# Copying the last quad of attention values on VectorE in place of ScalarE

### What is the reference?

```python
def block(x, ctx, Wq, Wk, Wv, Wo, bo, w_gate, w_up, w_down):   # x (16, 256, 256), ctx (16, 256, 192)
    Q, K, V = (split_heads(a) for a in (layernorm(x) @ Wq, ctx @ Wk, ctx @ Wv))
    attn = softmax(einsum('bhnd,bhmd->bhnm', Q, K) * 16 ** -0.5)
    out = einsum('bhnm,bhmd->bhnd', attn, V)
    x = x + merge_heads(out) @ Wo + bo
    n = layernorm(x)
    gate, up = n @ (w_gate / 127).T, n @ (w_up / 127).T        # 768 hidden columns
    return x + (silu(gate) * up) @ (w_down / 127).T
```

### Which lines change?

The copy of the second batch's last quad leaves ScalarE's stream and goes to VectorE's, between the low part of the first batch's second norm and the first division of the second batch. Two engines now copy quads of that batch, so the last quad counts on a semaphore of its own, and `back` waits for three counts of `pv_copied` of that batch and for the new one.

```diff
@@ semaphores
-        pv_ready, pv_copied = sem("pv_ready"), sem("pv_copied")
+        pv_ready, pv_copied, last_pv_copied = sem("pv_ready"), sem("pv_copied"), sem("last_pv_copied")
@@ VectorE
+            def copy_last_pv():
+                dve.wait_ge(pv_ready, NB * QUADS)
+                nc.vector.tensor_copy(o_t[1][:, QUADS - 1, :], bank(PV_BANK[-1])[:, 0:N]).then_inc(last_pv_copied, 1)
+
...
             count_flags()
             first_xt_low_second()
+            copy_last_pv()
             for t in range(NT):
                 divide(1, t)
             hidden(0, 0)
@@ ScalarE
             copy_pv(QUADS + 2)
             nc.scalar.activation(table_out[:], eps[:], ACT.Silu)
-            copy_pv(QUADS + 3)
             gate_silu(0, 0)
@@ TensorE
             def back(b, t):
 
-                pe.wait_ge(pv_copied, QUADS * (b + 1))
+                pe.wait_ge(pv_copied, QUADS if b == 0 else 2 * QUADS - 1)
                 if b == 0 and t > 0:
                     pe.wait_ge(normed, t)
                 elif b > 0:
+                    pe.wait_ge(last_pv_copied, 1)
                     pe.wait_ge(pair_exp, STEPS)
```

### What did one profiled run look like?

One profiled execution on the slowest core, in us unless ns is written; L12 is line 12 of the kernel. 1 busy time (PEld: TensorE's weight loads), 2 busy tenths in 40 slices (PEclk: granted clock), 3 DMA queues, 4 the chain that ended last, 5 costly groups with the idle time before them and its releaser, 6 DMA issues.

```text
span 77.5 us, 1568 instructions; the slowest of 8 cores (76.6 to 77.5 us)
## 1 busy us (share of the span) xinstructions
PE 67.8 (88%) x587; PEld 46.0 (59%) x587; DVE 50.5 (65%) x113; ACT 40.4 (52%) x81; POOL 28.8 (37%) x39
## 2 busy tenths in 40 slices
PE   1999999979968999999998999978999699999700
PEld 1999978846723434335444643547889378888200
DVE  4425358652889888988999968333567962585710
ACT  0800352350447987888768858693533292456200
POOL 5933005401200039998999923000033754000000
PEclk9999999999999999999999999999999999999985
DMA  1889932334679502999300000000000000030022
GB/s 7 215 217 257 273 106 76 102 102 137 139 40 169 191 7 27 117 89 141 46 0 4 0 8 0 0 0 0 8 0 0 0 0 0 0 135 8 0 73 71
DMA packets 5672, 5.36 MB, mean 69 GB/s; under 512 B 544, under 2 KB 4768, under 8 KB 5664
## 3 DMA queue, kind: packets, MB, share of 16 engines
q1 hardware_dynamic: 4000, 3.48, 15.5%
q0 software_dynamic: 1328, 1.18, 14.6%
q10 hardware_dynamic: 336, 0.59, 2.8%
HBM read 4.33 MB, written 0.52 MB: 63 GB/s over the span
## 4 chain that ended last, share of the span: by engine, by line
PE 63%; DVE 16%; ACT 9%; issue 4%; POOL 2%; DVEq 0%; POOLq 0%; ACTq 0%
PE banks L894 9%; PE banks L916 8%; PE banks L754 7%; PE banks L826 7%; PE banks L908 6%; DVE neg_max L422 5%; PE banks L712 5%; PE banks L735 5%; PE banks L723 4%; PE banks L768 3%; PE banks L864 3%; DVE largest L434 2%; DVE xn L382 2%; ACT L674 2%; DVE stats L357 2%
## 5 line engine op out<-in xcount | busy, mean ns | idle before, releaser
L422 DVE TENSOR_REDUCE neg_max<-banks 128x2 f16<-128x512 f32 x32 | 20.5, 690 | 4.3 <-PE banks L754 4.2
L605 ACT ACTIVATE probs<-banks 128x1024 f32<-128x1024 f32 x16 | 16.3, 1019 | 0.5 <-PE banks L788 0.5
L754 PE MATMUL banks<-k_stack,q_stack 64*128 64x256 f16 x64 | 10.6, 273 | 1.6 <-DVE neg_max L422 1.0
L788 PE MATMUL banks<-q_aug,k_stack 64*128 64x256 f16 x64 | 10.6, 274 | 0.0
L599 ACT ACTIVATE q_aug<-banks 128x256 f16<-128x256 f32 x16 | 6.1, 383 | 8.2 <-PE banks L771 8.1
L894 PE MATMUL banks<-xt_h,w 128*128 128x256 f16 x48 | 9.2, 273 | 0.5 <-DVE xt_l L460 0.5
L826 PE MATMUL banks<-probs,v_pad 128*32 128x256 f32 x128 | 9.2, 387 | 0.0
L894 PE MATMUL banks<-xt_l,w 128*128 128x256 f16 x48 | 9.2, 273 | 0.0
L754 PEld LDWEIGHTS banks<-k_stack,q_stack 64*128 64x128 f16 x64 | 3.4, 94 | 9.0 <-DVE neg_max L422 7.2
L916 PE MATMUL banks<-ident 128*128 128x128 f32 x34 | 6.5, 379 | 1.7 <-POOL ones L267 1.7
L630 ACT ACTIVATE probs<-banks 128x256 f32<-128x256 f32 x12 | 4.5, 379 | 6.0 <-PE banks L894 6.0
(11 more groups left out here) (79 smaller groups left out, 109.4 us busy)
## 6 DMA issues: line engine op xcount, KB each, us to landing
x<-in_x SPq DMA_DIRECT2D x2, 256.0 KB, 6.1
out<-x SPq DMA_DIRECT2D x4, 128.0 KB, 2.4
ctx_f<-in_ctx_t ACTq DMA_DIRECT2D x2, 192.0 KB, 6.1
w<-in_wg POOLq DMA_DIRECT2D x1, 384.0 KB, 6.8
w<-in_wu POOLq DMA_DIRECT2D x1, 384.0 KB, 7.3
w<-in_wd POOLq DMA_DIRECT2D x1, 384.0 KB, 9.0
wq_f<-in_wq SPq DMA_DIRECT2D x1, 256.0 KB, 6.3
wo_f<-in_wo SPq DMA_DIRECT2D x1, 256.0 KB, 7.8
```

What stands on the lines that cost most here:

```text
L422: nc.vector.tensor_reduce(neg_max[s % NEG_MAXES][:, :, HALF * e], bank(MAX_BANK[e]).rearrange("q (h k) -> q h k", h=NT), AXX, ALU.max, neg ...
L605: nc.scalar.activation(probs[b][:, p].rearrange("k e j q -> k e (j q)"), banks[:, first:first + 2, :], ACT.Exp).then_inc(pair_exp, 1)
L754: last = nc.tensor.matmul(bank(MAX_BANK[e])[:, N * h:N * (h + 1)], q_stack[b][half(e), column(b, p), P * h:P * (h + 1)], k_stack[b][half(e ...
L788: last = nc.tensor.matmul(bank(SCORE_BANK[s % 2] + e)[:, N * k:N * (k + 1)], k_stack[b][half(e), column(b, p), P * k:P * (k + 1)], q_aug[s ...
```

### What were the times without the change?

| | |
|---|---|
| median of 3 runs | 79.79 us (79.54 to 79.82) |
| the profiled execution: time | 79.55 us |
| the profiled execution: span of its slowest core | 77.5 us (cores 76.6 to 77.5) |
| busy: TensorE, VectorE, ScalarE, GpSimd | 88%, 65%, 52%, 37% of the span |
| chain that ended last: TensorE, VectorE, ScalarE | 63%, 16%, 9% of the span |
| ScalarE's table load for Silu (line 674) | from 51.00 us, 1.28 us long |
| the activation on 128x2 elements behind it (line 674) | from 52.30 us, 0.20 us long |
| ScalarE's first Silu (line 630) | from 52.67 us, 0.38 us long |

### What happened to the run time?

The edit saved 0.6% of the run time.

The changed kernel took 0.994 of the time of the kernel before, with a 95% interval of 0.9923 to 0.9957: of 79.83 us, the median of the kernel before in the same comparison, that is 0.48 us less (0.34 to 0.61). The median of the changed kernel was 79.47 us; the ratio leaves out the few runs of 85 us and more, in which some cores had a lower granted clock (0.83 to 0.92 in those of the changed kernel), and the medians do not, so it is not their quotient.

What follows compares the result with a forecast made beforehand. The prediction took TensorE to set the pace where the change acts, waiting once for ScalarE's copy; removing that wait gave 79.79 - 0.38 = 79.41 us. It predicted 79.42 us, between 79.15 and 79.75 us.

Steps and rivals of the forecast that it cites:

- The gap on TensorE is worth 0.38 us: Between the first gate and up chunk and the transposes back: start at about 52.45 us instead of 52.83 us, 0.38 us gained.
- VectorE's copy costs about 0.4 us and hides: In VectorE's idle time from 51.50 to 53.52 us: the 128x256 copy ends near 51.9 us, delaying nothing on VectorE.
- All behind it moves up as a whole: Behind the transposes: division, projection, second batch's norm and feed-forward matmuls hang on TensorE and were expected to move forward together.
- ScalarE's saved 0.37 us brings nothing more, and the wait added on TensorE hides: ScalarE's first Silu waits for TensorE's matmuls anyway; the added wait, one instruction for each transposed tile, should hide.
- The strongest way to a slower end: Beside GpSimd's subtractions: two more VectorE instructions stretched by 0.3 us would end at about 80.0 us; slower had chance 0.05.
- The sum, 79.79 - 0.38 us: Whole kernel: the 0.38 us gap taken off 79.79 us gives 79.41 us, a gain of 0.48%.
- the forecast of 0.48: Whole kernel: 0.48% gain; chance 0.43 for faster by over 0.5%, 0.52 for within 0.5%.

### Why was the prediction nearly right, and which term it left out?

The main cause of the measured 0.48 us (0.34 to 0.61): TensorE used to stand between its first gate and up chunk (eight matmuls) and the transposes of the attention output until ScalarE, held up by a table load of 1.28 us, had copied the last quad; with the copy done early it does not. The start of the transposes moved from 1.27 to 0.89 us behind the first matmul of the chunk, and the stretch from that matmul to the last residual went from 21.58 to 21.16 us. That it is the moment and not the engine is shown from both sides: with the copy left on ScalarE, but ahead of the table load, the kernel took 0.995 of the time (0.9926 to 0.9975); with the copy on VectorE, but held back until after the table load, it took 1.0004 (0.9979 to 1.003).

- *The gap on TensorE is worth 0.38 us.* Right: 1.27 - 0.89 = 0.38 us. It was read from the matmuls' spacing, eight of them in 0.87 us, and not from the idle time of 0.22 us that the trace of the kernel before prints ahead of the transposes. That idle time counts from the modelled end of the last matmul, though the next could have started at the spacing of 0.11 us; with the wait gone, the transposes start while the matmuls' modelled ends still lie ahead.
- *VectorE's copy costs about 0.4 us and hides.* Right: it took 0.42 us and ended half a microsecond before the transposes' first weights are loaded. VectorE's idle time ahead of its first division fell from 2.02 to 1.25 us: the copy, whose row begins 0.08 us before the row ahead of it ends, took 0.34 us of it, and the earlier transposes the rest.
- *All behind it moves up as a whole.* Right: from the second batch's normalisation to the last residual it was 12.98 us before and after, on the slowest cores. A gain early in the feed-forward part could have been lost at the wait for that norm; it was not, as the norm itself hangs on the moved work.
- *ScalarE's saved 0.37 us brings nothing more, and the wait added on TensorE hides.* Right for the first: with a copy of the same size that nothing reads put back on ScalarE the changed kernel still took 0.9937 of the time before (0.9912 to 0.9961). The wait was not measured by itself, but no idle time stands ahead of the transposes in the kernel with it.
- *The strongest way to a slower end: the moved work falls differently beside GpSimd's subtractions, and two more VectorE instructions are stretched.* It did not happen: the two normalisations took 1.44 us before and after.
- *The sum, 79.79 - 0.38 us.* This is the step that was mis-sized, by one term left out: the transposes themselves went faster. From their first to the next chunk's first matmul it was 53.76 - 52.83 = 0.93 us before and 53.06 - 52.19 = 0.87 us after, 0.06 us more gained. With it the sum is 0.44 us, and the stretch shows 0.42 us, which is 0.53% of 79.83 us; the 0.02 us between them are within what starts given to 0.01 us allow. The traces alone show the missing term, at 0.05 to 0.06 us on the cores: the measured gain of 0.34 to 0.61 us holds 0.38 and 0.44 us alike. In per cent the forecast of 0.48 lies inside the measured 0.43 to 0.77, but it put a little more weight on less than half a per cent than on more; the interval has both, and the ratio itself, 0.6% less, is above.

### What carries over to other kernels?

Look for a short instruction that another engine waits for and that stands behind a table load in its queue; give it to an idle engine or put it ahead of the load, whichever is free first, since either brought the same here within what could be measured. Size the wait by the spacing of the instructions around it, from the last start before it to the first start behind it, as the printed idle time of pipelined matmuls was too small here (0.22 us printed, 0.38 us gained). Before trusting that such a gain reaches the end, follow the next waits on the chain and see that what they wait for moves up too.

### What did the runs show of the hardware?

The pause on TensorE cost a little more here than its length. Behind the wait the first weight load and the first transpose share one start, 52.83 us; without the wait the load starts at 52.08 us, 0.11 us ahead of the first transpose and beside the last gate and up matmuls, and the eight transposes take 0.87 us in place of 0.93 us up to the next matmul. With VectorE's copy held back until after the table load there was a wait again, the first load started 0.03 us ahead of the first transpose, and they took 0.90 us. Counted from the first load it was 0.93 us up to the next matmul in both kernels with a wait, which fits a first load that is no longer hidden beside earlier matmuls. The Trainium skill says, in "TensorE: Matmul & The Clock Gate", section "Architectural detail: the array is 16× 32×32, not 1× 128×128", that TensorE's queue can pull a weight load ahead of matmuls still in flight. The trace of the kernel after agrees: the load starts at 52.08 us, beside the pair of matmuls from 51.97 us on.

The switch of ScalarE's table cost only the load here. Before the change the load ran from 51.00 to 52.28 us, 0.01 us behind the copy ahead of it, and the next activation started at 52.30 us. The Trainium skill, "ScalarE: Activation LUTs", section "What ACT_TABLE_LOAD costs", gives about 1283 ns for the load and about 1380 ns more for a drain. The first agrees with the 1.28 us of the trace, the second does not appear in it, and the measurement decides.

The same copy of 128x256 float32 values from PSUM to SBUF took 0.37 us on ScalarE and 0.42 us on VectorE.
